# Two neighbour stages folded into a six-layer transformer stage, its inner normalisation in two VectorE operations a half, and re-ordered leads of four attention stages and of the ternary feed-forward stage

**Profile.** One profiled execution on the slowest core, in us unless ns is written; L12 is line 12 of the kernel. 1 busy time (PEld: TensorE's weight loads), 2 busy tenths in 40 slices (PEclk: granted clock), 3 DMA queues, 4 the chain that ended last, 5 costly groups with the idle time before them and its releaser, 6 DMA issues. The chain is left out here.

```text
span 4393.8 us, 69685 instructions
## 1 busy us (share of the span) xinstructions
PE 3966.3 (90%) x27258; PEld 2110.3 (48%) x27258; DVE 2659.9 (61%) x4515; ACT 2073.1 (47%) x5389; POOL 1238.0 (28%) x1020
## 2 busy tenths in 40 slices
PE   7989878896899999999999999999999999996988
PEld 2544334342455555555555555555555555552543
DVE  2321247532777777768776877678767777774432
ACT  1222213121566555666566666555666656661232
POOL 0000000000533455326522653336523552330000
PEclk8999989897999999999999999999999999997899
DMA  1000000001200111002100110011100210000000
GB/s 62 1 22 1 12 20 1 20 0 34 66 18 18 40 39 37 16 16 59 32 18 13 52 47 18 18 30 50 35 16 16 59 35 13 18 18 32 1 23 19
DMA packets 70823, 114.50 MB, mean 26 GB/s; under 512 B 21676, under 2 KB 41320, under 8 KB 70248
## 3 DMA queue, kind: packets, MB, share of 16 engines
q1 hardware_dynamic: 70504, 110.11, 9.1%
HBM read 61.85 MB, written 4.19 MB: 15 GB/s over the span
## 5 line engine op out<-in xcount | busy, mean ns | idle before, releaser
L1866 POOL TENSOR_TENSOR l2f_by_token<-l2f_by_token,l2f_sin_part 128x512 f32<-128x512 f32 x384 | 508.4, 1326 | 1735.3 <-DVE l2f_sin_part L1731 1735.3
L41 PE MATMUL l2f_ps<-l2f_wqkv,l2f_xs 128*128 128x512 f32 x1152 | 677.9, 588 | 62.8 <-DVE l2f_sin_part L1731 36.4
L1944 ACT ACTIVATE l2f_by_token<-l2f_ps,l2f_neg_max 128x128 f32<-128x128 f32 x1536 | 547.3, 415 | 33.5 <-DVE l2f_neg_max L1739 33.5
L1872 POOL TENSOR_TENSOR l2f_by_token<-l2f_by_token,l2f_rnorm 128x512 f32<-128x512 f32 x384 | 409.9, 1098 | 204.1 <-ACT l2f_rnorm L1922 204.1
L42 PE MATMUL l2f_ps<-l2f_wqkv_low,l2f_xs 128*128 128x512 bf16 x1152 | 451.0, 392 | 0.0
L43 PE MATMUL l2f_ps<-l2f_wqkv,l2f_xs_low 128*128 128x512 bf16 x1152 | 448.9, 390 | 0.0
L1727 DVE TENSOR_TENSOR l2f_by_token<-l2f_ps,l2f_rotary 128x512 f32<-128x512 f32 x384 | 262.5, 684 | 199.6 <-ACT l2f_qk_squares L1911 195.5
L1911 ACT ACTIVATE l2f_qk_squares<-l2f_ps 128x512 f32<-128x512 f32 x384 | 222.0, 591 | 341.5 <-PE l2f_ps L43 341.5
L1944 ACT ACTIVATION_READ_ACCUMULATOR l2f_by_token<-l2f_ps,l2f_neg_max 128x1 f32 x1536 | 379.0, 255 | 0.0
L1586 PE MATMUL l2f_ps<-l2f_qT,l2f_wo 128*128 128x512 f32 x768 | 378.4, 615 | 0.0
L42 PE MATMUL l2f_ps<-l2f_lows,l2f_w 128*128 128x512 bf16 (+2 forms) x864 | 345.6, 400 | 0.0
(11 more groups left out here) (425 smaller groups left out, 7281.2 us busy)
## 6 DMA issues: line engine op xcount, KB each, us to landing
l2f_v_by_window<-l2f_v_by_window SPq DMA_DIRECT2D x168, 256.0 KB, 3.1
l2f_by_token<-in_L_ffn_Wqkv SPq DMA_DIRECT2D x72, 256.0 KB, 2.9
l2f_by_token<-in_L_ffn_W SPq DMA_DIRECT2D x36, 256.0 KB, 2.8
l2f_wo<-in_L_ffn_Wo SPq DMA_DIRECT2D x6, 1024.0 KB, 5.4
l2f_rotary<-in_rotary SPq DMA_DIRECT2D x6, 512.0 KB, 3.7
x<-in_xT SPq DMA_DIRECT2D x2, 1024.0 KB, 6.5
l0f_w<-in_L_ffn_W SPq DMA_DIRECT2D x2, 1024.0 KB
l1f_weights<-in_L_ffn_w SPq DMA_DIRECT2D x2, 1024.0 KB, 6.2
```

Source lines behind the costliest of these rows:

```text
L41: pe.matmul(out, weights[0].bitcast(F32R), moving[0].bitcast(F32R), start=start, stop=False)
L1866: pool.tensor_tensor(part, part, tsn[:, n % 2, :], ALU.add).then_inc(rope_ready.sem, 1)
L1872: pool.tensor_tensor(view, view, r, ALU.mult).then_inc(tok_ready.sem, 1)
L1944: ins = act.activation(prob[:, p % 2, (a2 * NT + t) * P:(a2 * NT + t + 1) * P], ps[:, h % 4, t * P:(t + 1) * P], ACT.Exp, bias=negmax[:, h ...
```

**Starting point.**

- time, median of 3 (lowest to highest): 4396.53 us (4391.08 to 4400.5)
- the profiled execution: 4395.61 us, span 4393.8 us
- busy in the span: PE 3966.3 us (90%), DVE 2659.9 (61%), ACT 2073.1 (47%), POOL 1238.0 (28%)
- L0 attention, L0 feed-forward: from 12 us, from 310 us
- L1 attention, ternary stage: from 495 us, from 615.5 us
- L2 attention, stage before the transformer: from 826 us, from 1031.6 us
- transformer, L3 attention: from 1087.8 us, from about 4023 us
- PE busy 1511 to 1992 (one layer, 481 us): 454.4 us, granted clock 0.99
- PE busy 1032 to 1088 and 1088 to 1108: 27.3 us at 0.61, 0 us
- PE busy 656 to 820 (ternary passes, 164 us): 143.0 us, granted clock 0.93

**Reference program.**

```python
x = x + L0_xattn(norm(x), ctx);  x = x + L0_ffn(norm(x))    # 16 heads of 64; mixture of LoRA experts
x = x + L1_xattn(norm(x), ctx);  x = x + L1_ffn(norm(x))    # 8 heads of 32; ternary weights (below)
x = x + L2_xattn(norm(x), ctx);  x = x + L2_ffn(norm(x))    # 16 heads of 16; six-layer transformer (below)
x = x + L3_xattn(norm(x), ctx);  x = x + L3_ffn(norm(x))    # 16 heads of 16; 8 experts, 2 a token

def L1_ffn(x):                       # hidden 1024
    act = lambda x: clip(round(x * 127 / max|x|), -128, 127) * max|x| / 127      # max over a token's features
    wq  = lambda w: clip(round(w / mean|w|), -1, 1) * mean|w|
    h = silu(depthwise_conv3(act(x) @ wq(w1).T))
    return act(h) @ wq(w2).T

def L2_ffn(x):                       # six layers; x here is the normalised stream, not the outer one
    for i in range(6):
        q, k, v = split(shift(x) @ Wqkv[i])          # 16 heads of 64; shift: half of the features one token later
        q, k = rotary(l2norm(q) * qs[i]), rotary(l2norm(k) * ks[i])
        x = local_attention(q, k, v) @ Wo[i] + x     # windows of 64, this and the one before
        xn = norm(shift(x)) * g[i] + bln[i]
        a, gate = split(xn @ W1[i] + b1[i])          # 682 each
        x = (a * gelu(gate)) @ W2[i] + b2[i] + x
    return x
```

**Modification.**

- Attention stages: key, query, value and output (or feed-forward) weights and the small vectors each get a signal; keys wait for the key weights alone; order of loads is context, key, vectors, query, value, rest. The value projection alternates between banks 5 and 0.
- Ternary stage: a signal for each weight; magnitudes of the first weight are summed right behind the first mean; sum, mean and rounding of the second weight move into the first batch; the first two up-projections of the next batch are issued before the last roundings of a batch; the maximum over the first half of the hidden chunks moves to another place.
- The stages before and behind the transformer are gone as stages. Its prologue stores x, and normalises all four batches with buffers of their own; ScalarE writes the high part and VectorE the low part of the first layer's projection weights, in the order of use, and TensorE waits for each block. The stored x is reloaded behind the last scores and added for three batches before the second gate of the last pass, for the fourth at the end.
- Inner norm with gain and bias: was multiply, multiply-add, subtract in one step; is (x*g)*rstd in one step and (that + b) - high in a later one, two VectorE operations a half.

```diff
+    V_BANKS = (5, 0)
...
-        kv_loaded, loaded = s.sig("wk_wv_loaded"), s.sig("weights_loaded")
+        wk_loaded, wv_loaded, wq_loaded, loaded = s.sig("wk_loaded"), s.sig("wv_loaded"), s.sig("wq_loaded"), s.sig("weights_loaded")
+        vec_loaded = s.sig("vectors_loaded")
         ctx_loaded, vclear = s.sig("ctx_loaded"), s.sig("vblk_cleared")
...
-                load(bq[:, :], w["bq"])
-                load(bk[:, :], w["bk"])
-                load(bv[:, :], w["bv"])
+                load_vector(bq[:, :], w["bq"])
+                load_vector(bk[:, :], w["bk"])
+                load_vector(bv[:, :], w["bv"])
             if scale_in is not None:
-                load(qscale[:, :], scale_in.rearrange("(a n) -> a n", a=1).broadcast_to([P, 1]))
-            load(bo[:, :], w["bo"])
+                load_vector(qscale[:, :], scale_in.rearrange("(a n) -> a n", a=1).broadcast_to([P, 1]))
+            load_vector(bo[:, :], w["bo"])
+            if ffn:
+                load_vector(b1[:, :], w["b1"])
+            sp.dma_start(wq[:, :, :], w["wq"].rearrange("(k p) n -> p k n", p=P)).then_inc(wq_loaded.sem, 16)
+            sp.dma_start(wv[:, 0, :], w["wv"][0:P, :]).then_inc(wv_loaded.sem, 16)
...
                 load(w1[:, :, :], w["w1"].rearrange("(k p) n -> p k n", p=P))
                 load(w2[:, :, :], w["w2"].rearrange("(k p) n -> p k n", p=P))
-                load(b1[:, :], w["b1"])
             else:
                 load(wo[:, :, :], w["wo"].rearrange("(k p) n -> p k n", p=P))
-            sp.wait_ge(kv_loaded.sem, 64)
+            sp.wait_ge(wk_loaded.sem, 32)
+            sp.wait_ge(wq_loaded.sem, 16)
+            sp.wait_ge(wv_loaded.sem, 32)
...
-                    pe.wait_ge(kv_loaded.sem, 64)
+                    pe.wait_ge(wk_loaded.sem, 32)
...
-                if b:
-                    pe.wait_ge(v_taken.sem, v_taken.at(b))
+                if b == 0:
+                    pe.wait_ge(wv_loaded.sem, 32)
+                if b >= 2:
+                    pe.wait_ge(v_taken.sem, v_taken.at(b - 1))
                 for n in range(VB):
                     for k, rows in CK:
-                        ins = pe.matmul(ps[:, 5 + n, 0:VW], ctx2[0:rows, k, b, :, :], wv[0:rows, k, n * VW:(n + 1) * VW],
+                        ins = pe.matmul(ps[:, V_BANKS[b % 2] + n, 0:VW], ctx2[0:rows, k, b, :, :], wv[0:rows, k, n * VW:(n + 1) * VW],
...
-                        pe.wait_ge(loaded.sem, n_loads[0])
+                        pe.wait_ge(wq_loaded.sem, 16)
                         pe.wait_ge(k_taken.sem, KF)
...
+                    else:
+                        pe.wait_ge(v_taken.sem, B)
...
-                if j == 0:
-                    if b == 0:
-                        pe.wait_ge(v_taken.sem, B)
-                elif j == 1:
+                if j == 1:
                     pe.wait_ge(mt_taken.sem, mt_taken.at(b, 1))
-                elif j <= 3:
+                elif 2 <= j <= 3:
                     if b:
                         pe.wait_ge(x_done.sem, x_done.at(b - 1, 1))
-                else:
+                elif j:
                     pe.wait_ge(p_ready.sem, p_ready.at(b, j - 3))
...
+                if b == 0 and c == 0:
+                    pe.wait_ge(loaded.sem, n_loads[0])
...
+                if b == 0 and f == 0:
+                    pe.wait_ge(loaded.sem, n_loads[0])
...
-                    dve.wait_ge(loaded.sem, n_loads[0])
+                    dve.wait_ge(vec_loaded.sem, n_vectors[0])
...
-                    src = ps[half, 5:5 + VB, 0:VW].rearrange("p a (j g e) -> p (a j) g e", g=2, e=hd)
+                    src = ps[half, V_BANKS[b % 2]:V_BANKS[b % 2] + VB, 0:VW].rearrange("p a (j g e) -> p (a j) g e", g=2, e=hd)
...
-        loaded, vec_loaded = s.sig("weights_loaded", 16), s.sig("vectors_loaded", 16 * 2)
+        loaded, vec_loaded = [s.sig(f"w{n + 1}_loaded") for n in range(2)], s.sig("vectors_loaded", 16 * 2)
...
-                extra[1].append(("weights", 0, 1))
+                extra[1] += [("wsum", 0, 1), ("wmean", 0, 1), ("weights", 0, 1)]
             else:
-                extra[1].append(("largest", b - 1))
+                extra[1].append(("largest", b - 1, 1))
             if b + 1 < B:
...
+            if b + 1 < B:
+                extra[7] = [("up", b + 1, 0), ("up", b + 1, 1)] + extra[7] + [("largest", b, 0)]
+            else:
+                extra[5].insert(0, ("largest", b, 0))
             return extra
 
-        order = [("mean", 0), ("var", 0), ("scale", 0), ("maxturn", 0, 0), ("sums", 0), ("spread", 0, 0),
-                 ("round", 0, 0, 0), ("round", 0, 0, 1), ("weights", 0, 0)]
+        order = [("mean", 0), ("wsum", 0, 0), ("var", 0), ("scale", 0), ("maxturn", 0, 0), ("wmean", 0, 0), ("spread", 0, 0),
+                 ("weights", 0, 0), ("round", 0, 0, 0), ("round", 0, 0, 1), ("up", 0, 0), ("up", 0, 1)]
         for b in range(B):
             extra = slots(b)
-            order += [("up", b, 0), ("up", b, 1)]
...
                 order.append(("conv", b, c))
                 if c + 2 < NH:
                     order.append(("up", b, c + 2))
                 order += extra[c]
-        order += [("largest", B - 1)] + [("down", B - 2, c) for c in range(NH)] + [("maxturn", B - 1, 1), ("spread", B - 1, 1)]
+        order += [("largest", B - 1, 1)] + [("down", B - 2, c) for c in range(NH)] + [("maxturn", B - 1, 1), ("spread", B - 1, 1)]
         order += [("update", B - 2)]
         for c in range(NH):
             order += [("round", B - 1, 1, c), ("down", B - 1, c)]
...
-            for dst, src in ((w[:, 0, :].rearrange("p (k n) -> p k n", k=KD), a["L1_ffn_w1"].rearrange("(k p) n -> p k n", p=P)),
-                             (w[:, 1, :].rearrange("p (k n) -> p k n", k=NH), a["L1_ffn_w2"].rearrange("(k p) n -> p k n", p=P))):
-                sp.dma_start(dst, src).then_inc(loaded.sem, 16)
+            sp.dma_start(w[:, 0, :].rearrange("p (k n) -> p k n", k=KD), a["L1_ffn_w1"].rearrange("(k p) n -> p k n", p=P))\
+                .then_inc(loaded[0].sem, 16)
             for dst, src in ((cw[:, :, :], a["conv_w_columns"].rearrange("p (k n) -> p k n", k=NH)),
                              (cb[:, :], a["L1_ffn_conv_b"])):
                 sp.dma_start(dst, src).then_inc(vec_loaded.sem, 16)
-            sp.wait_ge(loaded.sem, 32)
+            sp.dma_start(w[:, 1, :].rearrange("p (k n) -> p k n", k=NH), a["L1_ffn_w2"].rearrange("(k p) n -> p k n", p=P))\
+                .then_inc(loaded[1].sem, 16)
+            for n in range(2):
+                sp.wait_ge(loaded[n].sem, 16)
             sp.wait_ge(vec_loaded.sem, 32)
...
-            def sums():
-                pe.wait_ge(ws_ready.sem, 1)
-
-                pe.matmul(ps[:, Y_BANKS[0], 0:2], K.mean[:, :], wsum[:, :], start=True, stop=True).then_inc(wm_ready.sem, 1)
+            def mean_of_weights(n):
+                pe.wait_ge(ws_ready.sem, n + 1)
+
+                pe.matmul(ps[:, Y_BANKS[0], n:n + 1], K.mean[:, :], wsum[:, n:n + 1], start=True, stop=True).then_inc(wm_ready.sem, 1)
 
...
-                dve.wait_ge(loaded.sem, 32)
-                for n in range(2):
-                    ins = dve.tensor_reduce(wsum[:, n:n + 1], w[:, n, :], AX.X, ALU.add, apply_absolute_value=True)
-                ins.then_inc(ws_ready.sem, 1)
-
-                dve.wait_ge(wm_ready.sem, 1)
-                chained(w_step, dve.tensor_scalar(wmean[:, :], ps[:, Y_BANKS[0], 0:2], 1.0 / HID, 1e-5, ALU.mult, ALU.max))
-                dve.reciprocal(winv[:, :], wmean[:, :]).then_inc(wmean_ready.sem, 1)
-                dve.wait_ge(wmean_ready.sem, 1)
+            def sum_of_weights(n):
+                dve.wait_ge(loaded[n].sem, 16)
+                dve.tensor_reduce(wsum[:, n:n + 1], w[:, n, :], AX.X, ALU.add, apply_absolute_value=True).then_inc(ws_ready.sem, 1)
+
+            def mean_of_weights(n):
+                dve.wait_ge(wm_ready.sem, n + 1)
+                chained(w_step, dve.tensor_scalar(wmean[:, n:n + 1], ps[:, Y_BANKS[0], n:n + 1], 1.0 / HID, 1e-5, ALU.mult, ALU.max))
+                dve.reciprocal(winv[:, n:n + 1], wmean[:, n:n + 1]).then_inc(wmean_ready.sem, 1)
+                dve.wait_ge(wmean_ready.sem, n + 1)
 
...
                     scales(b, *at)
                 elif what == "round":
                     rounded(b, *at)
                 elif what == "up":
                     up(b, *at)
-                elif what == "conv" and at[0] == 5:
-                    largest(b, 0)
                 elif what == "update":
...
-                if QUANT[b, n] == 0:
-                    act.wait_ge(wmean_ready.sem, 1)
+                if b == 0:
+                    act.wait_ge(wmean_ready.sem, n + 1)
                 act.activation(step_b[:, 2 * n + b % 2, :], ps[:, MAX_BANK, :], ACT.Copy, scale=wmean[:, n:n + 1])\
...
-            act.wait_ge(vec_loaded.sem, 32)
...
+                    if b == 0 and c == 0:
+                        act.wait_ge(vec_loaded.sem, 32)
...
-def local_transformer(nc, K, a):
```

(213 more changed lines are left out.)

6 lines of the change are left out of this document (3 added, 3 removed).

**Predicted.** The prediction took TensorE, busy 90% of the span, to bound the kernel, with only its idle time to win. Its terms, 38 + 10 + 16 + 15 + 53 + 1 = 133 us, gave 4263 us, range 4215 to 4320.

**Outcome.** Run time went down by 2.6%.

The changed kernel takes 4280.39 us (median of 4, 4277.44 to 4284.4) against 4393.81 for the kernel before beside it: ratio 0.9741, 95% interval 0.9724 to 0.9758, so about 114 us less (121 to 106). The forecast was 4263 us, 4215 to 4320, faster.

A forecast was written before the change was run, and what follows sets the result against it.

The forecast's parts named there:

- Folded stages: Around the transformer: a shorter lead to its first projection gives about 38 us, less idleness behind it 10 us.
- Ternary stage: Ternary stage: first projection about 22 us after its start instead of 34.5, small gaps removed: minus 16 us.
- Attention stages: Leads of the four attention stages: less waiting for value weights and banks gives 15 us.
- Passes: Transformer passes: 2.3 of 4.0 us of TensorE's waits come back, 53 us over 23 passes, 1.5 in the last.
- The strongest rival forecast: In each of 23 passes, finer waits and re-placed steps meet turned blocks worse, adding 6 us: 4405 us, chance 0.02.

**Why the prediction was right, and where it was not.**

**The measured outcome.** The kernel took 4280 us, 114 less, where 4263 were forecast. It is faster because TensorE idles some 97 us less, mostly at the leads and ends of stages, and is busy 21 us less, since stretches at half clock that had followed idle times are gone. The largest part is the folding of the two neighbour stages into the transformer: alone it is worth 55 us (47 to 63). Next come the value products in two sets of banks in the attention stages, 33 us alone (25 to 40), the ternary stage, 30 us alone (20 to 40, of which its own stage shows 20), and the order of the attention loads, 14 us alone (6 to 21). The new inner norm alone is worth 4 us (-3 to 11), which is no difference from none. Together these come to 136 us, 22 more than the 114 of the whole; that is about what the intervals allow together, and no run tells whether the parts overlap.

**Folded stages: right.** The forecast was 38 us for the lead and 10 behind; measured 43.8 (38.9 of idle time, the rest TensorE's clock) and 10.8 in the traces. All norm products of the prologue run nearly without a gap, the sixteen for the means in 8.8 us at a mean granted clock of 0.81, where the old stage did them batch by batch, in a stretch with 27.3 of 56 us busy at 0.61. The last ends at 998.2, 19.7 us into the stage; the forecast had that end after 20 to 32 us. The first projection starts at 1003.68. The low parts of the splits take VectorE from 1002.3 to 1014.5, 12 us where the forecast had 9, and 4.5 of them are waits for ScalarE's high parts; after three units TensorE waits 5.8 us for the first rotation behind them.

**Ternary stage: right.** Forecast 16, measured 20.1, of which 15.6 are idle time: the first product comes 19.9 us into the stage (34.5 before; the forecast had 22), and the remaining 5.5 come from the passes.

**Attention stages: the term was mis-sized, 15 forecast, 41 measured in the traces.** The term added up TensorE's waits, and of these 16.6 us went, as forecast. What it put at nothing is the clock behind the waits: TensorE's busy time in the four stages fell by another 24.5 us, 13.4 of them in the first. A gap of 1.29 us had been priced at 1.29 us. In the first attention stage three such gaps, each waiting for ScalarE to empty the one set of banks, stood between four groups of value products, and the granted clock went from 1.00 to 0.50 there in the kernel before, from the second half of the 50s to nearly 80 us into the span. With the banks alternating and nothing else changed, the granted clock from 60 to 80 us was 1.00 instead of 0.53 and the stage 16.3 us shorter, of which the gaps are 3.9. Five kernels with the gaps (the one before, and those with the inner norm, the transformer's ends, the ternary stage or the order of loads alone) showed 0.50 to 0.62 from 60 to 70 us; three without them (the changed kernel, that with one ScalarE step moved, and the one with the banks alone) showed 1.00. Against the other kernels with the gaps the stage is 6 to 17 us shorter. Part of the 41 is luck of the profiled executions: in kernels that do not touch them the first stage took 288.7 to 298.3 us and the last 166.0 to 181.7 us. So the 8.5 us of the last stage in particular, whose idle time fell by 4.2, are not shown to be the edit's. The Trainium skill's page "TensorE: Matmul & The Clock Gate" describes in "A second HAM failure mode: psum-queue depth-cycling" a clock that swings because TensorE pauses briefly between groups of matmuls as banks are cycled; the trace agrees, with 0.53 against 1.00.

**Passes: wrong.** The forecast had TensorE wait 4.0 us a pass behind the two halves of the inner norm and 2.3 of them given back by two shorter VectorE steps, 53 us in all. With the inner norm changed alone the kernel took 4394.82 us, ratio 0.9990 (0.9974 to 1.0006), and layers 2 to 5 took 1918.8 us against 1917.3. The saved VectorE work was real (busy 350 us a layer instead of 357), but the reasoning followed one engine. The second half moved one unit forward, and ScalarE, which takes its steps in order, came to that half's high part before it had squared the next unit. A chain of VectorE's scaling, ScalarE's high part, ScalarE's square and VectorE's rotation then ended one wait of 2.60 us, where before there had been 1.55 and 2.42. The waits of a pass still fell by 0.6 us, but TensorE's busy time rose by 2.4 us a layer of four passes (452.6 to 455.0, granted clock 0.99) and took that back: in one pass read closely, products right behind the wait of 2.60 us took 0.63 to 0.65 us where the same ones before it took 0.39. Moving only ScalarE's step behind the square brought the wait to 1.24 us, a layer from 478.7 to 470.8 us, and the kernel to 4235.39 us, 45 us below the changed kernel by the medians and 55 by the ratios. Against the kernel before that is 2.1 us a pass, some 49 over 23 passes. So nearly all of the forecast's 53 us were there to be had, though 0.5 of the 2.1 us are clock and not waits, and the placement of one ScalarE step withheld them.

**The strongest rival forecast**, that new step positions cost 6 us a pass, had the right mechanism and a far too large size: they cost what the shorter steps gave, about 2 us a pass. Its time of 4405 us does not follow from its own terms either: 4263 and 23 times 6 make 4401.

**The sum.** 133 us forecast, 118 in the profiled spans and 114 by the ratio: 50 us too much in the passes against 26 too little in the attention stages and about 10 in the rest. That these errors nearly met is luck. The terms for idle time outside the passes were good: 80 us forecast, and 85 went (38.9 and 14.3, with four passes in each, 15.6 and 16.6); what they left out is TensorE's clock.

**What to carry to other kernels.**

Where engines walk one list of steps in order, an operation that moves in the list moves for every engine that takes part in it: follow the step through each engine to the next thing that TensorE waits for, and place each engine's share of a step where its inputs are already there. Price a short, repeated gap of TensorE with the clock behind it, reading the durations of equal matmuls after the gap; 3.9 us of gaps cost another 3.5 to 13.5 us behind them here. Before forecasting small parts from one profile, see how much a stage that no edit touches differs between executions: here 10 to 16 us. Splitting a stage's time into TensorE's idle and busy time helps there, since the idle part repeats within about 2 us and the busy part carries the clock.

**What was unexpected of the hardware.**

- Gaps of 1.29 us, with 4.3 us of dense matmuls between them, were followed by 10 to 31 us at half clock in five kernels (in the kernel before 0.53 from 60 to 80 us); with a gap of 2.60 us in each pass TensorE's busy time was 4.3 us a layer longer, beside the gap itself, and one of 1.24 us left the clock at 1.00 over whole layers.
- Half clock did not slow every product: the 32 key products of 128x256 in the first attention stage took 18.44 us at a granted clock of 0.50 (20 to 40 us, the kernel with one ScalarE step moved) and at 1.00 (the changed kernel).
- The half-speed stretches are not the same in every execution: the first attention stage, untouched, took 297.7, 288.7, 298.3 and 296.6 us in four kernels, and the last one 169.0, 179.2, 181.7 and 166.0.
- VectorE's scaling of the second half, with two inputs and its output in SBUF, took 1.62 us where the same operation on the first half took 0.74. GpSimd was at work beside the slow one (1242.97 to 1247.02, then 1246.97 on) and idle beside the quick one, and its own addition took 1.71 us then instead of 1.28. VectorE's reduction just ahead (1245.35), with one input in SBUF, took its usual 0.68 us beside GpSimd. That they share a way into memory was not tried here. The Trainium skill, "SBUF — State Buffer", section "SBUF: two separate sides", says that a VectorE operation with two SBUF inputs and a GpSimd operation that reads SBUF contend for one shared pair of ports and the later one blocks until the other's instruction ends; the durations agree with it.
